# Vision tower on eight cores: the image also in transposed form, tap weights as broadcasts, chunks by channels

## The chip, the cores and the metric

One Trainium2 chip; the kernel runs on its 8 cores, two for each of the four images, and the cores do not talk to each other. Engines are called PE (TensorE, the matrix engine), DVE (VectorE), ACT (ScalarE), POOL (GpSimd) and SP (SyncE, which issues the transfers). The metric is the device time of the slowest core in microseconds (us).

## The reference, cut to what matters

```
y     = relu(batchnorm(conv1_w @ x + b))            # 1x1, 64 -> 16 channels, per pixel
wdyn  = conv2_w @ y + conv2_b                       # 9 tap weights for each pixel, the same for all channels
out   = sum over k of unfold3x3(x)[:, :, k] * wdyn[:, k]
h     = concat(cls_tok, out.reshape(b, h * w, c))   # memory order: one token is one (channel, row), its 64 features the columns
h     = h + gelu(ssm_fwd(layernorm(h))) + flip(gelu(ssm_bwd(flip(layernorm(h)))))
h     = h + expert_mlp(layernorm(h))                # 64 -> 256, gelu, top 1 of 8 experts
```
x is (4, 64, 64, 64). The state space layers are linear recurrences over 4,097 tokens with 64 complex states, run four tokens ("a quad") at a time.

## The kernel before, in words

A core computes the front of the whole image, then the outputs of its own half of the tokens (32 of the 64 channels; the odd cores work on the mirrored image). `front` holds what runs up to the recurrence, `tokens_out` the rest; each has one program per engine, in an order written out by hand, with semaphores between them.

The image lies as (half of the rows, channel) on 128 partitions and pixels along the free axis, and comes in two transfers behind `small`, the first with 320 KB. It is worked in four chunks of 8 rows in both halves, 512 columns each. For a chunk, `reduce` (L395) makes conv1 on PE, ACT's `relu` and a subtraction (`part`) make a value and its remainder, `weigh` (L404) multiplies them with `conv2`, a matrix that spreads one tap's weight over all 64 channels, into one of three PSUM banks, and DVE's `multiply` (L330) takes the product of this PSUM bank and the shifted image from SBUF. `add_up` (L413) transposes each product in four blocks and sums the nine taps in PSUM. PE runs `weigh` three taps ahead of `add_up`. `settle` (L558) copies the sum as g.h, `turn_in` (L423) multiplies it with a centring matrix (which takes the mean of a token off), `square` sums the squares, POOL's `norm` (L699 to L713) takes the root with pow and one Newton step, DVE's `scale` (L338) multiplies, `turn_out` (L433) transposes back and `keep_u` (L580) keeps u, the input of the recurrence. As a chunk is a band of rows of every channel, each chunk gives two of eight rows in every stretch of tokens, so all columns wait for the last chunk.

Beside it DVE, ACT and POOL make the matrices of the recurrence: POOL MP, MQ and M (L765 to L769), the subtraction of whole turns from angles (L773, L780), MP, MQ and N (L664, L790) and at last the low part of the expert weights, WdP (L793). DVE makes the table faded (L366).

Behind the last `keep_u`, PE enters u into the states (L818, L1012), DVE rotates, scans and rotates back (L1321 to L1377), PE adds what is within a quad (`within_forward`, `within_backward`, L1020 to L1027) and what leaves the state (`leave`, L1036), ACT takes the Gelu, and `turn_in` of tokens_out (L1064) transposes h and both directions' outputs into one sum. This goes in two items of 256 quads each; from the first `turn_in` on follow layernorm, hidden layer (L1083), gate and experts (L1161).

## Time and profile before

| | us |
|---|---|
| median of 3 runs | 135.19 (134.79 to 135.35) |
| the profiled execution's own time | 135.36 |
| its span on the slowest core | 133.6 |
| spans of the eight cores | 132.1 to 133.6 |
| PE, DVE, ACT, POOL busy | 113.7, 94.2, 55.4, 64.2 |

The span runs from the first to the last instruction of a core; the execution's time has 1.8 us more around it. Busy times of engines overlap. A matmul of fp32 data stands in the trace as two records, a transposing one as one.

### The profile page before, as it was taken

How to read it: one execution, taken by the hardware profiler on the slowest of the kernel's cores; microseconds unless marked ns; L12 is line 12 of the kernel's file. 1: busy time of each engine (PE TensorE's matmuls, PEld its weight loads, DVE VectorE, ACT ScalarE, POOL GpSimd, SP SyncE). 2: the span in 40 equal slices, each digit the busy share in tenths (PEclk: the TensorE clock that was granted, in tenths of full speed). 3: DMA queues.
4: the chain of work that ended last, by engine and by line, in shares of the span. 5: the costliest groups of instructions: out<-in, count | busy, mean ns of one | idle time of the engine just before them, and what ended most of it. 6: DMA issues, size and time to landing. Idle time of an engine off the chain costs nothing.

```text
span 133.6 us, 1954 instructions; the slowest of 8 cores (132.1 to 133.6 us)
## 1 busy us (share of the span) xinstructions
PE 113.7 (85%) x629; PEld 84.5 (63%) x629; DVE 94.2 (71%) x257; ACT 55.4 (41%) x142; POOL 64.2 (48%) x123
## 2 busy tenths in 40 slices
PE   0258999999998997999999987999799959799850
PEld 0105787996985996557878954887657628556430
DVE  4867597795667744755992558945779893979983
ACT  4369854389396195805104125511116711300000
POOL 3837899979969949340000130007333670071470
PEclk9999999999999999999999999999999999999998
DMA  4994000000000000000000000000000010010101
GB/s 73 240 287 157 0 2 2 5 0 0 2 0 0 5 0 0 0 0 5 0 0 0 0 2 0 0 5 0 0 0 0 0 39 0 5 39 0 39 2 39
DMA packets 1532, 3.18 MB, mean 24 GB/s; under 512 B 178, under 2 KB 946, under 8 KB 1522
## 3 DMA queue, kind: packets, MB, share of 16 engines
q1 hardware_dynamic: 1522, 3.06, 8.2%
q8 instruction: 5, 0.08, 0.3%
q14 instruction: 5, 0.04, 0.1%
HBM read 2.53 MB, written 0.52 MB: 23 GB/s over the span
## 4 chain that ended last, share of the span: by engine, by line
PE 64%; DVE 14%; ACT 7%; POOL 6%; issue 4%; DMA 3%; SPq 0%; POOLq 0%; DVEq 0%; ACTq 0%
PE bank L413 10%; PE bank L1161 10%; PE bank L404 7%; PE bank L818 6%; PE bank L1036 4%; DMA a_img<-in_image 3%; PE bank L395 3%; PE bank L423 3%; POOL b_guess L1574 2%; PE bank L1064 2%; PE bank L1118 2%; DVE b_stats L1385 2%; PE bank L433 2%; DVE b_half L1488 2%; PE bank L1146 2%
## 5 line engine op out<-in xcount | busy, mean ns | idle before, releaser
L330 DVE TENSOR_TENSOR a_prod<-bank,a_img 128x504 f32<-128x504 f32 (+1 forms) x36 | 24.0, 682 | 8.5 <-PE bank L404 8.3
L1161 PE MATMUL bank<-WdP,b_hid 128*128 128x512 f32 (+1 forms) x102 | 26.8, 404 | 0.0
L413 PE MATMUL bank<-consts,a_prod 128*128 128x128 f32 x144 | 22.3, 281 | 0.7 <-DVE a_prod L330 0.5
L413 PEld LDWEIGHTS bank<-consts,a_prod 128*128 128x128 f32 x144 | 18.5, 145 | 5.0 <-issue 1.6
L404 PE MATMUL bank<-a_ysb,a_conv 98*128 98x512 f32 x36 | 19.7, 559 | 2.0 <-DVE a_ysb L321 2.0
L1161 PEld LDWEIGHTS bank<-WdP,b_hid 128*128 128x128 f32 (+1 forms) x102 | 17.6, 182 | 5.0 <-issue 0.8
L1572 POOL TENSOR_SCALAR b_var<-b_mv 128x8 f32<-128x8 f32 (+1 forms) x3 | 0.7, 242 | 32.7 <-DVE b_mv L1389 32.7
L1477 DVE TENSOR_TENSOR b_ms<-bank,b_gate 128x512 f32<-128x512 f32 (+1 forms) x17 | 11.6, 685 | 1.8 <-PE bank L1161 1.3
L998 POOL TENSOR_TENSOR b_quarter<-b_half 128x256 f32<-128x256 f32 (+1 forms) x8 | 5.9, 738 | 13.2 <-DVE b_half L1488 13.0
L395 PE MATMUL bank<-a_img,small 128*96 128x512 f32 x8 | 5.9, 835 | 6.0 <-DMA a_img<-in_image 6.0
L404 PEld LDWEIGHTS bank<-a_ysb,a_conv 98*128 98x128 f32 x36 | 7.5, 212 | 4.0 <-issue 3.4
L1488 DVE TENSOR_TENSOR b_half<-b_ms 128x256 f32<-128x256 f32 (+1 forms) x17 | 8.1, 482 | 0.1
L1226 ACT ACTIVATE b_y<-bank 128x256 f32<-128x256 f32 x8 | 3.1, 383 | 11.9 <-PE bank L1036 11.9
L818 PE MATMUL bank<-u,LV 128*128 128x384 f32 (+1 forms) x32 | 7.8, 391 | 0.1
L701 POOL TENSOR_TENSOR a_guess<-a_var,minus_half 128x8 f32<-128x8 f32 (+1 forms) x5 | 7.3, 1461 | 0.4
L1036 PE MATMUL bank<-b_Z,N 128*128 128x256 f32 x32 | 7.5, 381 | 0.0
L571 ACT ACTIVATE a_sq<-bank 128x64 f32<-128x64 f32 (+1 forms) x26 | 5.4, 235 | 3.9 <-PE bank L423 3.9
L338 DVE TENSOR_TENSOR a_xn<-bank,a_factor 128x512 f32<-128x512 f32 (+1 forms) x5 | 3.0, 608 | 5.4 <-POOL a_factor L713 5.3
L1422 DVE TENSOR_TENSOR b_hid<-b_whole,b_hid 128x512 fp32r<-128x512 f32 (+1 forms) x10 | 6.6, 668 | 0.2
L580 ACT COPY u<-bank 128x512 f32<-128x512 f32 x4 | 2.5, 637 | 9.6 <-PE bank L433 9.6
L1036 PEld LDWEIGHTS bank<-b_Z,N 128*128 128x128 f32 x32 | 6.0, 190 | 0.8
L818 PEld LDWEIGHTS bank<-u,LV 128*128 128x128 f32 x32 | 4.8, 188 | 2.3 <-ACT u L580 0.7
...
## 6 DMA issues: line engine op xcount, KB each, us to landing
...
```

Of the source, the lines that this page charges most:

```text
L330: vec.tensor_tensor(prod[:, k, :, lo:hi], pW[k % NW][:].rearrange("p (r w) -> p r w", w=HW)[:, :, lo:hi], there[:, :, lo + dw:hi + dw], AL ...
L395: nc.tensor.matmul(pY[0:3 * 2 * CR], g.small[:, SMALL["conv1"]], img[:, HW + n * CH:HW + n * CH + CH], start=True, stop=True).then_inc(red ...
L404: nc.tensor.matmul(pW[k % NW][:], conv2[:, k].rearrange("y c b -> y (c b)"), ysb[n % 2][:], start=True, stop=True).then_inc(weighed, 1)
L413: last = nc.tensor.matmul(pS[:, 128 * j:128 * j + 128], prod[:, k, 2 * j:2 * j + 2, :], g.ident, is_transpose=True, start=(k == 0 and j == ...
L701: gp.tensor_tensor(y, x, g.minus_half[0:P, 0:T], ALU.pow).then_inc(newton, 1)
L818: last = nc.tensor.matmul(of_chunks(g.pV[side][t][:], first, end), g.LV[:, t, 2 * d + r, :], of_chunks(own(g.u, side, r), first, end), sta ...
L998: nc.gpsimd.tensor_tensor(to[0:P, 0:T], a[:, :, 0], a[:, :, 1], ALU.add).then_inc(adding, 1)
L1036: last = nc.tensor.matmul(pY[2 * d + r][:, q], g.N[:, n, d, slot:slot + 2, :], before(Z[n], d)[:, q], start=False, stop=(n == 1), skip_gro ...
L1161: last = nc.tensor.matmul(pE[n % NE][0:P], hid[i][value][:, h, t % 2, 128 * (t // 2):128 * (t // 2) + P], WdP[weight][:, h, :], start=(k = ...
L1422: vec.tensor_tensor(hid[i][1][:, h, par, c], whole[:, h, par, c], hid[i][0][:, h, par, c], ALU.subtract).then_inc(parted, 1)
L1477: vec.tensor_tensor(ms[n % 2][0:P].rearrange("p (e f) -> p e f", e=EX), pE[n % NE][0:P].rearrange("p (e f) -> p e f", e=EX), gate[i][0:P, ...
L1488: vec.tensor_tensor(half[k % 2][0:P, t % 2], a[:, 0], a[:, 1], ALU.add).then_inc(folded, 1)
```

## The change

- The image comes once more in transposed form: (row parity, column) on the partitions, (channel, row pair) along the free axis, as `even` and, one row shifted, `odd`, 2.1 MB more. The first form comes in four quarters, and conv1 of all pixels is made at once (`reduce` four times, then one ReLU over 128 partitions).
- Tap weights no longer pass through a spreading product. `weigh` makes the nine weights of all pixels by 12 small products into (row parity, column) partitions, `add_bias` keeps them in SBUF as `wdyn`, and `multiply` reads them as a broadcast over channels. Column shifts are made by the matrix that `add_up` transposes with (`later`, `earlier`) and by masks.
- Chunks are 16 channels each, in the order 3, 2, 0, 1 (`GROUP`): those of the other half of the tokens first, then the own ones. The sum of `add_up` already has tokens on its partitions; `settle` and the per-chunk `turn_in` go, and ACT's `moments` take sum and squares from PSUM (16 operations a chunk). The last chunk has bn_stats and bn_aggr on DVE. The centring goes into the matrices (`centre_b`).
- The state entered by the other half, the first own item and the last item are entered one after another (`enter_other`, `enter_own_first`, `enter_forward`), the scans are split in two.
- h of the own tokens stays in token layout (`h_own`): `bring_h` brings item 0's through PE, DVE adds item 1's.
- `keep_warm` issues products on a tile of ones whose result nobody reads: four of 512 columns at the start, one of 128 behind 16 of the steps. The diagonals go to ACT, the whole turns of the angles partly to DVE.

```diff
-CHUNKS = HALF_ROWS * HW // CH
...
+CHUNKS = TOKENS // (2 * CH)
...
+PAIRS = HW // 2
+CHANNELS = C // CHUNKS
...
+GROUP = (3, 2, 0, 1)
...
+ORDER = (4, 1, 7, 3, 0, 6, 5, 2, 8)
+SHIFTS = (0, -1, 1)
...
+            for n in range(4):
+                c = slice(QUARTER * n, QUARTER * (n + 1))
+                sp.dma_start(img[:, c], g.image_in[:, c]).then_inc(image_in[n], 16)
+            def rows(n):
+                sp.dma_start(even[:, n], g.even_in.rearrange("p (n c j) -> p n c j", n=CHUNKS, c=CHANNELS)[:, n]).then_inc(even_in[n], 16)
+                sp.dma_start(odd[:, n], g.odd_in.rearrange("p (n c j) -> p n c j", n=CHUNKS, c=CHANNELS)[:, n]).then_inc(odd_in[n], 16)
+            rows(0)
             sp.dma_start(g.consts[:], g.consts_in).then_inc(consts_in, 16)
...
+            rows(1)
...
+            rows(2)
+            rows(3)
...
+            vec.memset(idle[:], 1.0).then_inc(idle_made, 1)
...
+            v.wait_ge(halves, 2)
+            for d in range(2):
+                last = vec.tensor_scalar(near[:, d, :], steps4[:], fine[:, 0, d:d + 1], ROUND_INT, ALU.mult, ALU.add)
+            link(last)
...
+            for d in range(2):
+                last = vec.scalar_tensor_tensor(out=ang[:, d, :], in0=steps4[:], scalar=fine[:, 0, d:d + 1],
+                                                in1=near[:, d, :], op0=ALU.mult, op1=ALU.subtract)
...
+            def centre_b():
...
+                v.wait_ge(ssm_in, 16)
+                link(vec.tensor_reduce(B_mean[:], B, AX.X, ALU.add))
+                vec.scalar_tensor_tensor(out=Bc[:], in0=B_mean[:].unsqueeze(2).broadcast_to([128, 2 * 2, F]), scalar=-1.0 / F,
+                                         in1=B, op0=ALU.mult, op1=ALU.add).then_inc(centred, 1)
...
+            def add_bias(n):
...
+                k = slice(3 * n, 3 * n + 3)
+                found = pWd[n][:, 0:3 * PAIRS].rearrange("p (k j) -> p k j", k=3)
+                vec.scalar_tensor_tensor(out=wdyn[:, k], in0=found, scalar=g.small[:, SMALL["within"]][:, n:n + 1],
+                                         in1=g.small[:, SMALL["w2_bias"]][:, k].unsqueeze(2).broadcast_to([128, 3, PAIRS]),
+                                         op0=ALU.mult, op1=ALU.add).then_inc(biased, 1)
...
-                a = n * CH + (1 + dh) * HW
-                there = img[:, a:a + CH].rearrange("p (r w) -> p r w", w=HW)
-                vec.tensor_tensor(prod[:, k, :, lo:hi], pW[k % NW][:].rearrange("p (r w) -> p r w", w=HW)[:, :, lo:hi],
-                                  there[:, :, lo + dw:hi + dw], ALU.mult).then_inc(filtered, 1)
+                there = even[:, n] if dh == 0 else odd[:, n, :, 0:PAIRS] if dh < 0 else odd[:, n, :, 1:PAIRS + 1]
+                vec.tensor_tensor(prod[:, k], there, wdyn[:, k].unsqueeze(1).broadcast_to([128, CHANNELS, PAIRS]),
+                                  ALU.mult).then_inc(filtered, 1)
...
-                    if k == PART_AT and n == 0:
-                        part(1)
+                    if n == 0 and k % 3 == 0:
+                        add_bias(k // 3)
...
-                    if k == 1 and n != 1:
-                        scale(max(0, n - 1))
-                    if (n, k) == FINE_AT:
+                    if (n, k) == (0, 3):
+                        centre_b()
+                    if (n, k) == (0, 5):
                         fine_angles()
-                    if (n, k) == (3, 2):
+                    if (n, k) == (1, 1):
+                        scale(0)
+                    if (n, k) == (2, 1):
+                        scale(1)
+                    if (n, k) == (3, 0):
+                        scale(2)
+                    if (n, k) == (3, 7):
                         v.wait_ge(w1_high, 1)
...
+                        vec.tensor_tensor(g.W1P[1][:], g.W1[:], g.W1P[0][:], ALU.subtract)
+            v.wait_ge(added, CHUNKS * TAPS)
+            for t in range(TILES):
+                last = vec.bn_stats(last_stats[:, t, :], pS[CHUNKS - 1][:, F * t:F * t + F])
...
+            for t in range(TILES):
+                last = vec.bn_aggr(g.mv_last[:, t, :], last_stats[:, t, :])
...
+            scale(CHUNKS - 1)
...
-            scale(CHUNKS)
...
+            def keep_warm(steps, columns):
+
+                for _ in range(steps):
+                    nc.tensor.matmul(pWd[0][:, 0:columns], idle[:, 0:128], idle[:, 128:128 + columns], start=True, stop=True)
...
+                pe.wait_ge(image_in[n], 16)
+                nc.tensor.matmul(pY[2 * CR * n:2 * CR * (n + 1)], g.small[:, SMALL["conv1"]], img[:, QUARTER * n:QUARTER * (n + 1)],
...
-                nc.tensor.matmul(pW[k % NW][:], conv2[:, k].rearrange("y c b -> y (c b)"), ysb[n % 2][:],
-                                 start=True, stop=True).then_inc(weighed, 1)
+            def weigh(n):
...
+                w2 = g.small[:, SMALL["w2"]][:, 3 * BLOCKS_Y * n:3 * BLOCKS_Y * (n + 1)]
+                for j in range(BLOCKS):
+                    a = 1 + 128 * j - SHIFTS[n]
+                    last = nc.tensor.matmul(pWd[n][:, 0:3 * PAIRS].rearrange("p (m j) -> p m j", j=BLOCKS)[:, :, j], y[:, a:a + 128], w2,
+                                            start=(j == 0), stop=(j == BLOCKS - 1), skip_group_check=True)
...
+                moved = (g.ident, g.later, g.earlier)[k // 3]
...
-                for j in range(BLOCKS):
-                    last = nc.tensor.matmul(pS[:, 128 * j:128 * j + 128], prod[:, k, 2 * j:2 * j + 2, :], g.ident,
-                                            is_transpose=True, start=(k == 0 and j == 0), stop=(k == TAPS - 1 and j == BLOCKS - 1))
...
+                for b in range(BLOCKS):
+                    half, r = b // 2, b % 2
+                    part = prod[:, k].rearrange("p (h c) (a r) -> p h r c a", h=2, r=2)[:, half, r]
+                    last = nc.tensor.matmul(pS[n][:, 128 * b:128 * b + 128], part, moved, is_transpose=True,
...
-                    last = nc.tensor.matmul(pR[0:rows(p), 128 * j:128 * j + 128], tokens(p, j), g.center,
...
+            def enter_own_first():
...
+                pe.wait_ge(g.u_made, CHUNKS)
...
+                for t in range(2):
+                    for r in range(2):
+                        nc.tensor.matmul(g.pV[OWN][t][:, 0:256], g.LV[:, t, 2 * FWD + r, :], own(g.u, OWN, r)[:, 0:256],
+                                         start=(r == 0), stop=False, skip_group_check=True)
+                enter_end(nc, g, OWN).then_inc(g.entered_forward, 1)
...
+            pe.wait_ge(idle_made, 1)
+            keep_warm(4, CH)
+            for n in range(4):
+                reduce(n)
+            pe.wait_ge(idle_made, 2)
+            for n in range(3):
+                weigh(n)
+            turn_in_ends()
...
                 for k in range(TAPS):
-                    if k == 0 and n + 1 < CHUNKS:
-                        reduce(n + 1)
-                    if k + NW < TAPS:
-                        weigh(n, k + NW)
-                    elif n + 1 < CHUNKS:
-                        weigh(n + 1, k + NW - TAPS)
                     add_up(n, k)
-                    if (n, k) == (0, 3):
+                    if n < 2 and k < 8:
+                        keep_warm(1, 128)
+                    if (n, k) == (1, 2):
...
+                    if (n, k) == (2, 2):
+                        turn_out(1)
...
+                    if (n, k) in ((2, 6), (2, 7)):
+                        enter_other(True, k - 6)
+                    if (n, k) == (3, 1):
+                        turn_out(2)
...
+                    if (n, k) in ((3, 6), (3, 7)):
+                        enter_other(False, k - 6)
...
-            turn_in(CHUNKS)
...
-            turn_out(CHUNKS)
...
+            enter_own_first()
+            token_matrices()
+            turn_out_last()
...
-                nc.scalar.copy(g.h[:, n, :], pS[:]).then_inc(settled, 1)
...
+            def moments(p):
+
+                act.wait_ge(added, p * TAPS)
...
+                for t in range(TILES):
+                    last = nc.scalar.activation(where[:, t, :], pS[p - 1][:, F * t:F * t + F], ACT.Copy,
+                                                accum_out=total[p % 2][:, t:t + 1])
...
+                for t in range(TILES):
+                    last = nc.scalar.activation(sq[:, t, :], pS[p - 1][:, F * t:F * t + F], ACT.Square, scale=-float(F),
+                                                bias=total[p % 2][:, t:t + 1], accum_out=var[p % 2][:, t:t + 1])
...
+            round_off(part_turn, whole_turn, rounded_again)
+            moments(1)
...
-            for n in range(1, CHUNKS):
-                settle(n - 1)
...
+            keep_u(3)
+            act.wait_ge(counted, 1)
+            nc.scalar.copy(g.h_own[0][:].rearrange("p t f -> p (t f)"), pS[3][:]).then_inc(g.h_kept, 2)
+            act.wait_ge(w_out, 4)
+            nc.scalar.copy(g.KI[:].rearrange("p d i k -> p (d i k)"), pM[:]).then_inc(g.ki_made, 1)
+            keep_u(4)
...
-            link(gp.memset(N[:], 0.0))
...
+            gp.memset(N[:, :, FWD, 0, :], 0.0)
+            link(gp.memset(N[:, :, BWD, SLOTS, :], 0.0))
...
+            pool.wait_ge(centred, 1)
...
+            gp.tensor_tensor(four(MP, 2), over(Bd[:, :, 0, :], 2), fan(k_(4)), ALU.mult)
...
-            gp.tensor_tensor(diag[:], g.ident.unsqueeze(1).broadcast_to([128, 2, 128]), D.unsqueeze(2).broadcast_to([128, 2, 128]),
-                             ALU.mult).then_inc(diag_made, 1)
...
             norm(1)
             pool.wait_ge(rounded_again, 2)
             gp.tensor_tensor(part_turn[:], part_turn[:], near[:], ALU.subtract).then_inc(turns_made, 1)
...
+            norm(2)
             tt(four(MP, 4), over(Cs[:, 0:2].rearrange("p i d f -> p (i d) f"), 4), fan4(Pc), ALU.mult)
-            part(3)
-            norm(2)
             tt(four(MQ, 4), over(Cs[:, 1:3].rearrange("p i d f -> p (i d) f"), 4), fan4(Qc), ALU.mult)
+            norm(3)
...
-            norm(3)
+            pool.wait_ge(counted, 2)
+            gp.tensor_scalar(g.var_last[:], g.mv_last[:, :, 1], LN_EPS, None, ALU.add).then_inc(g.last_newton, 1)
+            pool.wait_ge(g.last_newton, 1)
+            gp.tensor_tensor(g.guess_last[:], g.var_last[:], g.minus_half[:], ALU.pow).then_inc(g.last_newton, 1)
             pool.wait_ge(wd_high, 1)
             gp.tensor_tensor(g.WdP[1][:], g.Wd, g.WdP[0][:], ALU.subtract)
-            norm(4)
...
+        def bring_h():
+
+            pe.wait_ge(h_kept, 2)
+            pe.wait_ge(freed_forward, 2)
+            nc.tensor.matmul(pTurn[0][:], g.ident, g.h_own[0][:].rearrange("p t f -> p (t f)"), start=True, stop=False,
+                             skip_group_check=True)
...
-        enter_own(0)
+        first_end()
         pe.wait_ge(end_kept, 2)
-        within_forward()
-        within_backward(0)
+        within(FWD, 1, True)
+        enter_forward(0)
+        enter_back(0)
+        within(FWD, 0, False)
+        pe.wait_ge(g.u_made, 5)
+        within(BWD, 0, True)
+        bring_h()
         leave(FWD, 0)
         leave(BWD, 0)
         turn_in(0)
-        within_backward(1)
-        enter_own(1)
         leave(FWD, 1)
+        within(BWD, 1, False)
+        enter_back(1)
         turn_out(0)
         hide_whole(0)
...
+        def fade_tables():
...
         def state_other():
...
+            for t in range(2):
+                last = vec.scalar_tensor_tensor(out=g.faded_product[:, t], in0=pV[OTHER][t][:], scalar=-1.0 if t else 1.0,
+                                                in1=g.faded[:, t], op0=ALU.mult, op1=ALU.mult, accum_out=g.sums[:, t:t + 1])
...
+            vec.tensor_tensor(z_other[:], g.sums[:, 0:1], g.sums[:, 1:2], ALU.add).then_inc(summed_up, 1)
...
             cos, sin = (g.tab[:, BWD, t, 1:2] for t in range(2))
...
+            if i == 1:
+                v.wait_ge(h_kept, 1)
+                vec.tensor_tensor(hs[i][:], pTurn[i][:].rearrange("p (t f) -> p t f", f=F), g.h_own[i][:], ALU.add).then_inc(summed_h, 1)
...
         vec.memset(Z[1][:, FWD, 0:1], 0.0)
-        rotate_forward(0, CHUNKS - 1)
+        fade_tables()
         state_other()
-        rotate_forward(CHUNKS - 1, CHUNKS)
-        scan_forward()
-        v.wait_ge(scanned, 1)
+        rotate_forward(1, 1)
+        last_scale()
+        scan_forward(1, 1)
+        states(FWD, 1)
+        rotate_forward(2, 0)
+        scan_forward(2, 0)
         states(FWD, 0)
+        v.wait_ge(state_made, 1)
         scan_backward(0)
         states(BWD, 0)
-        states(FWD, 1)
```

## Rows read from the trace of the kernel before

**Rows 1.** The page, part 1: busy time, share of the span and instructions.

```profile
PE 113.7 (85%) x629; PEld 84.5 (63%) x629; DVE 94.2 (71%) x257; ACT 55.4 (41%) x142; POOL 64.2 (48%) x123
```

**Rows 2.** Instructions of DVE in order of time: start us, us, engine, line.

```profile
11.28 1.28 DVE L330 TENSOR_TENSOR a_prod<-bank,a_img 128x504 f32<-128x504 f32 x2 [0.95 <-PE bank L404]
...
26.94 1.45 DVE L345 SCALAR_TENSOR_TENSOR a_part_turn<-a_steps,a_fine,a_ang 128x513 f32<-128x513 f32 x2
...
52.37 2.85 DVE L366 TENSOR_TENSOR faded<-fade,tab 128x512 f32<-128x512 f32 x2
...
86.36 0.69 DVE L1422 TENSOR_TENSOR b_hid<-b_whole,b_hid 128x512 fp32r<-128x512 f32 x1
...
92.44 0.22 DVE L1442 TENSOR_TENSOR b_gl<-b_gl,b_gs 128x64 f32<-128x64 f32 x1
...
107.50 1.83 DVE L1422 TENSOR_TENSOR b_hid<-b_whole,b_hid 128x512 fp32r<-128x512 f32 x2
```

**Rows 3.** Instructions of PE in order of time, the last `add_up`.

```profile
50.25 1.47 PE L413 MATMUL bank<-consts,a_prod 128*128 128x128 f32 x12
```

**Rows 4.** The chain that ended last, in order of time: start us, us, what.

```profile
5.96 2.00 PE bank L395 x2
...
15.50 0.85 PE bank L413 x4
...
20.25 0.24 PE bank L404
20.49 0.44 PE bank L413 x4
...
21.61 0.86 PE bank L395 x2
...
53.16 0.89 PE bank L423 x8
...
61.63 0.64 ACT u L580
...
69.39 3.45 PE bank L1036 x16
72.85 1.32 PE bank L1064 x12
...
82.81 1.88 PE bank L1090 x16
...
88.78 1.16 DVE b_stats L1385 x8
89.97 0.66 DVE b_mv L1389 x8
```

**Rows 5.** Windows: us, busy us of the five engines, PEclk, DMA share, GB/s.

```profile
6.00:8.00 2.00, 2.00 (x3) 0.41 (x4) 1.90 (x5) 0.01 (x1) 1.75 (x3) 1.00 1.00 288
```

**Rows 6.** Instructions of ACT in order of time, the ReLU.

```profile
7.99 0.77 ACT L550 ACTIVATE a_yf<-bank,a_bn 32x512 f32<-32x512 f32 x1 [3.48 <-PE bank L395]
```

**Rows 7.** Instructions of POOL in order of time.

```profile
18.25 1.26 POOL L765 TENSOR_TENSOR a_MP<-a_ssm,a_coef 128x640 f32<-128x640 f32 x1
...
22.32 0.60 POOL L769 TENSOR_TENSOR a_M<-a_MP,a_MQ 128x64 f32<-128x64 f32 x2
...
31.30 2.38 POOL L780 TENSOR_TENSOR a_part_turn<-a_part_turn,a_near 128x1026 f32<-128x1026 f32 x1
33.63 2.34 POOL L664 TENSOR_TENSOR a_MP<-a_ssm,a_Pc 128x1280 f32<-128x1280 f32 x1
...
51.68 2.39 POOL L793 TENSOR_TENSOR WdP<-ffn,WdP 128x1024 fp32r<-128x1024 f32 x1
...
91.10 1.66 POOL L1574 TENSOR_TENSOR b_guess<-b_var,minus_half 128x8 f32<-128x8 f32 x1
...
107.72 1.05 POOL L998 TENSOR_TENSOR b_quarter<-b_half 128x256 f32<-128x256 f32 x1 [0.80 <-DVE b_half L1488]
```

**Rows 8.** L330, `multiply`, all instructions: min, median, max in ns.

```profile
L330 DVE TENSOR_TENSOR a_prod<-bank,a_img x36: 660/683/693, 11.3 to 47.8; 128x504 f32<-128x504 f32 x24, 128x512 f32<-128x512 f32 x12
```

635 lines of the change are left out of this document (279 added, 356 removed).

## The prediction

> **What bounds the kernel now.** I read the busy times first, then the chain in order of time, then the instructions of VectorE and GpSimd in order of time. TensorE is busy for 85% of the span [rows 1], and the chain is mostly TensorE's. Two stages matter here, since all behind the first `turn_in` of the second half stays as it is.
>
> The multiply stage runs from the first product at 11.28 [rows 2] to the last `add_up`: the last three of them (12 transposes) stand together from 50.25 and end at 51.7 [rows 3]. Each of its 36 steps costs TensorE one spreading product of `weigh`, 0.24 us, and four transposes, 0.44 us, which follow each other without a gap [rows 4]. So TensorE sets 0.67 us per tap. VectorE's product is 0.68 us long and could start every 0.60 us (two in 1.28) [rows 2]: VectorE is only a little less full.
>
> The second stage begins when u of the last chunk is kept at 62.3 (61.63 and 0.64). From there TensorE works without a gap until the last `leave` ends at 72.85, and `turn_in(0)` ends at 74.2 [rows 4]. What comes behind it takes 135.36 - 74.2 us and is nearly untouched, so I compare the end of `turn_in(0)`.
>
> **Start of the multiply stage.** Before, the first product needs one image piece of 320 KB, one `reduce` and two activations. After, `reduce` needs four quarters, 1.05 MB, behind 84 KB of small. The first piece and small are 0.42 MB, and `reduce` starts on them at 5.96 [rows 4]; at 288 GB/s [rows 5] the further 0.71 MB up to the fourth quarter take 2.5 us more: 8.5. `keep_warm(4, 512)` starts near 1.5 behind a memset. A product of 512 columns costs 2.0 us at the start of the kernel and 0.86 us later [rows 4]: TensorE's two levels, 1.2 and 2.4 GHz. Its four end between 7.3 (the rise comes on the way) and 8.3. Four `reduce` then take 3.4 us at the high level, 6.8 us at the low one. I take the high one, since four dense products stand ahead: 11.3. ReLU adds 0.77 [rows 6], the first `weigh`, four products of few columns, 0.94 (eight such take 1.88) [rows 4], `add_bias` 0.25. First product: 13.4, bounds 12 and 17. VectorE's own prelude (an estimate: the small operations up to the turns by 7.5, then three us for `near`, its addition and `ang`, by 1.45 us for two operations of 513 elements [rows 2]) ends near 10.5, hidden behind the image and `reduce`; it costs something only if it lasted 2 us longer.
>
> **VectorE in the multiply stage.** The products now take both inputs from SBUF. A free operation of 512 elements with two SBUF inputs lasts 0.69 us (L1422), as the product with a PSUM input does [rows 2]. So the product does not become cheaper: 36 x 0.61 = 22.0 us. Beside them stand `add_bias` 3 x 0.25, `centre_b` 0.9 (two passes over 256 elements, half of 0.69 and a start each), `fine_angles` 1.45, `scale` 0.3 and twice 0.61, and the subtraction of W1P 0.4: 5.0 us. VectorE alone would need 27.0 us, TensorE 0.44 us per tap plus 0.22 for `keep_warm(1, 128)` in two chunks (0.89/4) [rows 4] and some 7 us of other matrices, about 27 as well, mostly side by side. So a stage of 24 us of transposes and spreading on TensorE becomes one that VectorE bounds, and 13.4 + 27.0 would end it near 41.
>
> **What the two SBUF inputs cost.** This decides. At 52.37 two such operations (L366) start while GpSimd runs the 2.39 us subtraction of WdP, 51.68 to 54.07. They take 2.85 us, not 1.29: the first ends at 54.62, 0.55 us behind GpSimd [rows 2, 7]. At 107.50 two L1422 take 1.83 us, not 1.29; the second waits for a GpSimd operation that came in at 107.72 and ends at 108.77 [rows 2, 7]: GpSimd gets its turn between two of VectorE's. All 36 products with a PSUM input stay between 660 and 693 ns [rows 8], though GpSimd is busy in most of that stage. So each long GpSimd operation under the products costs VectorE its length less some 0.07 us. These are: MP to M0, 18.25 to 22.92, 4.67 us; the subtraction of whole turns, 2.38; MP and MQ of N, 2.34 each [rows 7]. They follow `centre_b`, `norm(1)` and `norm(2)`, each of which has its input within the stage. Sum 11.7, less 0.3, gives 11.4. The many 0.2 us operations I price at 0.5 together; GpSimd's own chain grows by some 0.4 us at each of them, which puts N past the last product. If VectorE won every turn instead, it would itself wait in `scale(1)` and `scale(2)` for GpSimd's late `norm`, and end within 1 us of the same time.
>
> The Trainium skill (SBUF — State Buffer, "SBUF: two separate sides") says that the pair of ports is an exclusive lock for a whole instruction, and counts a VectorE operation with two SBUF inputs among those that need it. The trace agrees for the long operations: 54.62 behind 54.07. Taken for every instruction, the rule would have GpSimd's pow hold the port too, and the sum would be rival D's, 4 us more; the row at 92.44 (below) speaks against that part of it.
>
> Last `add_up`: 13.4 + 27.0 + 11.4 + 0.5 + 0.5 = 52.8, before 51.7.
>
> **From the last add_up to the resumed stream of TensorE.** Gone are the copy of h, `turn_in(4)` (0.89), Square and the reduction, together about 2.8 us; added is `bn_stats` and `bn_aggr`, 1.8 us (1.16 and 0.66) [rows 4]. But the last two items are now serial: `scale(3)` 0.69, `turn_out` 0.60, u 0.64, `enter_own_first` with its end 2.3, end at +6.1; `rotate_forward` 1.2; `last_scale` 1.3; `turn_out_last` 0.6; u 0.64; the two end copies 0.3 and the hops. GpSimd puts the WdP subtraction (2.39) right behind the last root (1.66, and 0.3 ahead of it) [rows 7], from +3.8 to +6.2, and the two-input operations of `state_other` stand behind it: 0.6 us more. Sum 11.1 us, before 10.6 (51.7 to 62.3).
>
> **TensorE's stream.** Eight entering and nine `within` products of 256 columns at 3.45/8 us are 7.3 us, `bring_h` 0.86, the two `leave` 3.45 [rows 4]: 11.6 us, before 10.5 (parts of the KI work were done earlier, under the wait for u). Then the last Gelu and four transposes, 0.9 us; before 1.3 us. The scans of VectorE (some 5 us) are hidden behind it.
>
> **Sum.** 52.8 + 11.1 + 11.6 + 0.9 = 76.4 against 74.2: +2.2 us. In the later part ScalarE's `rest(1)` goes and VectorE adds h (0.69), and four transposes (0.44) go: zero. 135.36 + 2.2 = 137.6 for a run like the profiled one, which is 0.17 us above the median of the runs: I forecast 137.4.
>
> **Rivals.**
> - A: the port costs the products nothing. Against it stand L366 and L1422; for it that the products read a broadcast row. Then the last `add_up` is at 41.4, the tail without its 0.6, and `turn_in(0)` ends at 64.4: 125.4 us. This lies on the other side, and more generally the sign turns if fewer than 9.8 us are left of the 12.0. Chance 0.14.
> - B: half of the port's price, since GpSimd's own operands of MP and MQ are broadcasts and may leave gaps. No row shows such a gap. 137.4 - 6 = 131.4 us. Chance 0.13.
> - C: TensorE's clock falls. Cold, four transposes take 0.85 us instead of 0.44 [rows 4], the level of 1.2 GHz against 2.4. Before, each tap has 0.24 us of products with data; after, chunks 0 and 1 have 0.22 of `keep_warm`, but chunks 2 and 3 nothing, and stalls lengthen each tap. Cold in the first two chunks, a tap is 0.85 + 0.43 = 1.28 us, 23.0 us for 18 where VectorE would need 19.5: 141. Cold all the stage, it is 150. Chance 0.15.
> - D: GpSimd's pow also holds the port, three of them under the products at 1.66: +4 us, or the first product only comes at 17: 141.5. Against the first: at 92.44 a two-input operation runs in 0.22 us inside the pow of 91.10 to 92.76 [rows 2, 7]. Chance 0.08.
> The forecast itself has 0.50, with 134 to 140.5 as its own range: its sign hangs on a difference of 2.2 us between sums of some 25.
>
> The Trainium skill (TensorE: Matmul & The Clock Gate, "Part 4: PE-mode transpose") says that transposes don't count as work for the clock; that is rival C's mechanism, for which it speaks. The trace of before mixes both kinds and doesn't separate them.
>
> **Numbers.** The range of 130.5 to 142.5 leaves out A and the worse half of C. 0.5% (0.7 us) is about what these runs can tell from no change. Faster: A, nearly all of B (0.12), and 0.10 from the forecast's lower edge, 0.36. Same: 0.08. Slower: the rest, 0.56.
>
> **What would show it.** Products of about 0.68 us alone, but some 1.8 to 2.9 us where a long GpSimd operation stands beside them; GpSimd's 640 element operations longer than 1.26; VectorE full from 13 to 52 and TensorE with gaps; four transposes in 0.44. The forecast is wrong if the products stay at 0.68 throughout, if the last `add_up` ends before 48, or if four transposes take 0.85 us for long.

## The result and the profile after

The changed kernel takes 146.31 us (median of 4 runs, 146.03 to 147.91), the kernel before 135.24 in the same setting: ratio 1.086, 95% interval 1.077 to 1.096. The forecast was 137.4 with a range up to 142.5. The sign came out, by luck (see "Why the prediction was wrong"); the size did not. The profiled execution took 146.43 us, its slowest core has a span of 144.7, its eight cores 138.6 to 144.7 (132.1 to 133.6 before). Medians, here and below, are over all runs of a kernel; ratios go by its fast runs, in which no die lags behind the other at a lower clock. Where each stretch ends (before: [rows 2 to 4]):

| us | before | forecast | after |
|---|---|---|---|
| first product | 11.3 | 13.4 | 12.3 |
| last `add_up` ends | 51.7 | 52.8 | 56.7 |
| TensorE's stream resumes | 62.3 | 63.9 | 71.5 |
| end of `turn_in(0)` | 74.2 | 76.4 | 84.6 |
| from there to the end of the execution | 61.2 | 61.2 | 61.8 |

The page of the kernel after, its busy times (beside [rows 1]) and the granted clock in 40 slices of 3.6 us:

```profile
PE 120.2 (83%) x623; PEld 91.9 (64%) x623; DVE 103.7 (72%) x271; ACT 48.2 (33%) x173; POOL 66.5 (46%) x121
...
PEclk9999699599999869755899999999999999999995
```

TensorE's busy time grew, though its spreading products went: the idle products of `keep_warm` take 12.6 us, and it runs at 1.2 GHz (slices of 5) from 25.3 to 28.9 and from 61.5 to 68.7. The products of the kernel after, by form (beside [rows 8]; busy us, mean ns, idle time before them):

```profile
L363 DVE TENSOR_TENSOR a_prod<-a_odd,a_wdyn 128x512 f32<-128x512 f32 x24 | 22.3, 958 | 1.1 <-DMA a_odd<-in_odd 1.1
...
L363 DVE TENSOR_TENSOR a_prod<-a_even,a_wdyn 128x512 f32<-128x512 f32 x12 | 10.4, 865 | 0.1
```

VectorE in order of time, kernel after (beside [rows 2]), and under it GpSimd (beside [rows 7]):

```profile
20.02 2.77 DVE L363 TENSOR_TENSOR a_prod<-a_even,a_wdyn 128x512 f32<-128x512 f32 x1
22.71 2.75 DVE L363 TENSOR_TENSOR a_prod<-a_odd,a_wdyn 128x512 f32<-128x512 f32 x2
...
35.38 0.69 DVE L374 TENSOR_TENSOR a_xn<-bank,a_factor 128x512 f32<-128x512 f32 x1 [2.99 <-POOL a_factor L718]
35.99 2.23 DVE L363 TENSOR_TENSOR a_prod<-a_odd,a_wdyn 128x512 f32<-128x512 f32 x1
...
43.38 0.69 DVE L374 TENSOR_TENSOR a_xn<-bank,a_factor 128x512 f32<-128x512 f32 x1 [0.94 <-POOL a_factor L718]
43.99 4.94 DVE L363 TENSOR_TENSOR a_prod<-a_odd,a_wdyn 128x512 f32<-128x512 f32 x2
...
53.06 0.42 DVE L394 TENSOR_TENSOR W1P<-W,W1P 128x256 fp32r<-128x256 f32 x1 [1.12 <-ACT W1P L653]
53.41 0.69 DVE L363 TENSOR_TENSOR a_prod<-a_odd,a_wdyn 128x512 f32<-128x512 f32 x1
56.77 1.15 DVE L397 BATCH_NORM_STATS2 a_last_stats<-bank 128x6 f32<-128x64 f32 x8 [2.67 <-PE bank L442]
```

```profile
19.77 1.25 POOL L762 TENSOR_TENSOR a_MP<-a_Bc,a_coef 128x640 f32<-128x640 f32 x1
20.99 1.25 POOL L673 TENSOR_TENSOR a_MQ<-a_Bc,a_coef 128x640 f32<-128x640 f32 x1
...
31.09 1.36 POOL L706 TENSOR_SCALAR a_var<-a_var 128x8 f32<-128x8 f32 x1 [5.45 <-ACT a_sq L588]
...
35.31 2.37 POOL L771 TENSOR_TENSOR a_part_turn<-a_part_turn,a_near 128x1026 f32<-128x1026 f32 x1
...
43.31 2.33 POOL L673 TENSOR_TENSOR a_MP<-a_ssm,a_Pc 128x1280 f32<-128x1280 f32 x1
45.72 2.66 POOL L673 TENSOR_TENSOR a_MQ<-a_ssm,a_Qc 128x1280 f32<-128x1280 f32 x1
```

The reader sees the port of the prediction at work, the one that VectorE needs for a second SBUF input and that GpSimd's operations use: a product that should last 0.68 us ends 0.5 us behind GpSimd's long operation (22.79 behind 22.24, 38.22 behind 37.68, 48.93 behind 48.38). It sees a second thing that the forecast left out: VectorE idle for 2.99, 0.94 and 1.12 us ahead of `scale(1)`, `scale(2)` and W1P. In the tail, TensorE of the kernel after in order of time:

```profile
59.22 0.74 PE L457 MATMUL bank<-consts,a_xn 128*128 128x128 f32 x4 [1.96 <-DVE a_xn L374]
60.63 3.78 PE L531 MATMUL bank<-u,LV 128*128 128x256 f32 x8 [0.68 <-ACT u L598]
64.34 1.01 PE L806 MATMUL bank<-uC,carry 64*128 64x1 f32 x4
65.28 1.22 PE L491 MATMUL bank<-N,a_M 128*128 128x128 f32 x4
...
71.54 1.13 PE L998 MATMUL bank<-u,KI 128*128 128x256 f32 x4 [0.30 <-ACT b_end_raw L1266]
```

The four entering products of 256 columns (two records each) take 3.78 us here and 1.99 at the high clock (below). From 65.28 to 69.92 `token_matrices` follow. But this is the slowest core. Behind the same two waits these products take 3.78 us in four of the eight cores, 2.93 to 3.68 in three, and in core 3, whose clock does not fall there, 1.99:

```profile
57.59 0.66 PE L457 MATMUL bank<-consts,a_xn 128*128 128x128 f32 x4 [1.96 <-DVE a_xn L374]
58.92 1.99 PE L531 MATMUL bank<-u,LV 128*128 128x256 f32 x8 [0.68 <-ACT u L598]
```

The metric is the slowest core, so it pays for a fall that most of the cores have.

### The profile page after: what moved, and what is told of

It is laid out like the page before. It is cut to its first block, busy times and chain, and to the rows that moved or that the text cites. A ratio compares the mean times of both kernels' runs of the same rounds, so it can differ in the third digit from the quotient of the medians.

```text
span 144.7 us, 1964 instructions; the slowest of 8 cores (138.6 to 144.7 us)
## 1 busy us (share of the span) xinstructions
PE 120.2 (83%) x623; PEld 91.9 (64%) x623; DVE 103.7 (72%) x271; ACT 48.2 (33%) x173; POOL 66.5 (46%) x121
## 3 DMA queue, kind: packets, MB, share of 16 engines
q1 hardware_dynamic: 2962, 5.24, 13.4%
## 4 chain that ended last, share of the span: by engine, by line
PE 49%; DVE 22%; DMA 7%; POOL 6%; ACT 6%; issue 6%; SPq 2%; POOLq 0%; DVEq 0%; ACTq 0%
PE bank L1148 9%; PE bank L442 8%; DMA a_odd<-in_odd 7%; DVE a_prod L363 7%; PE bank L1009 4%; PE bank L531 3%; PE bank L491 3%; POOL b_guess L1595 2%; PE bank L998 2%; ACT a_sq L588 2%; PE bank L413 2%; PE bank L1105 2%; DVE b_stats L1402 2%; PE bank L1034 2%; DVE b_half L1506 2%
## 5 line engine op out<-in xcount | busy, mean ns | idle before, releaser
L442 PE MATMUL bank<-consts,a_prod 128*128 128x128 f32 x144 | 25.8, 317 | 5.6 <-DVE a_prod L363 4.5
L442 PEld LDWEIGHTS bank<-consts,a_prod 128*128 128x128 f32 x144 | 21.9, 209 | 7.9 <-DVE a_prod L363 6.3
L363 DVE TENSOR_TENSOR a_prod<-a_odd,a_wdyn 128x512 f32<-128x512 f32 x24 | 22.3, 958 | 1.1 <-DMA a_odd<-in_odd 1.1
L413 PE MATMUL bank<-a_idle 128*128 128x128 f32 (+1 forms) x40 | 12.6, 416 | 1.6 <-DVE a_y L284 1.6
L1495 DVE TENSOR_TENSOR b_ms<-bank,b_gate 128x512 f32<-128x512 f32 (+1 forms) x17 | 11.6, 685 | 1.8 <-PE bank L1148 1.3
L413 PEld LDWEIGHTS bank<-a_idle 128*128 128x128 f32 x40 | 8.0, 240 | 4.1 <-issue 2.5
L363 DVE TENSOR_TENSOR a_prod<-a_even,a_wdyn 128x512 f32<-128x512 f32 x12 | 10.4, 865 | 0.1
L588 ACT ACTIVATE a_sq<-bank,a_total 128x64 f32<-128x64 f32 x24 | 7.2, 325 | 0.1
L706 POOL TENSOR_SCALAR a_var<-a_var 128x8 f32<-128x8 f32 (+1 forms) x4 | 2.6, 643 | 8.7 <-ACT a_sq L588 8.6
L1217 ACT ACTIVATE b_y<-bank 128x256 f32<-128x256 f32 x8 | 3.0, 386 | 10.8 <-PE bank L1009 10.8
L970 POOL TENSOR_TENSOR b_res<-b_eighth,b_hs 128x128 f32<-128x128 f32 (+1 forms) x8 | 3.6, 447 | 4.7 <-DVE b_hs L1512 4.3
L588 ACT ACTIVATION_READ_ACCUMULATOR a_sq<-bank,a_total 128x1 f32 x24 | 5.2, 217 | 0.0
## 6 DMA issues: line engine op xcount, KB each, us to landing
consts<-in_consts SPq DMA_DIRECT2D x1, 324.0 KB, 11.2
a_ssm<-in_ssm SPq DMA_DIRECT2D x1, 320.0 KB, 11.7
```

Of the source, the lines that this page charges most:

```text
L363: vec.tensor_tensor(prod[:, k], there, wdyn[:, k].unsqueeze(1).broadcast_to([128, CHANNELS, PAIRS]), ALU.mult).then_inc(filtered, 1)
L413: nc.tensor.matmul(pWd[0][:, 0:columns], idle[:, 0:128], idle[:, 128:128 + columns], start=True, stop=True)
L442: last = nc.tensor.matmul(pS[n][:, 128 * b:128 * b + 128], part, moved, is_transpose=True, start=(k == 0 and b == 0), stop=(k == TAPS - 1 ...
L588: last = nc.scalar.activation(sq[:, t, :], pS[p - 1][:, F * t:F * t + F], ACT.Square, scale=-float(F), bias=total[p % 2][:, t:t + 1], accu ...
L1495: vec.tensor_tensor(ms[n % 2][0:P].rearrange("p (e f) -> p e f", e=EX), pE[n % NE][0:P].rearrange("p (e f) -> p e f", e=EX), gate[i][0:P, ...
```

## The experiments

The first seven kernels of the table change one thing in the changed kernel (no_port two), the others combine such edits. The table gives each kernel's median and its ratio to the kernel before, with the 95% interval.

| kernel | us | ratio |
|---|---|---|
| psum_taps | 141.24 | 1.044 (1.041 to 1.047) |
| short_pool | 143.06 | 1.058 (1.056 to 1.060) |
| no_port | 140.61 | 1.042 (1.037 to 1.047) |
| warm_tail | 142.09 | 1.051 (1.048 to 1.054) |
| later_scale | 144.85 | 1.069 (1.064 to 1.074) |
| held_transfers | 146.83 | 1.088 (1.083 to 1.094) |
| no_idle_products | 146.15 | 1.077 (1.072 to 1.083) |
| all_three | 137.13 | 1.011 (1.007 to 1.015) |
| trio_no_warm | 135.63 | 1.002 (0.999 to 1.005) |
| no_port_warm_tail | 138.51 | 1.022 (1.019 to 1.025) |
| five_edits | 134.92 | 0.996 (0.993 to 1.000) |
| six_edits | 135.16 | 0.997 (0.994 to 1.000) |
| five_no_idle | 131.53 | 0.970 (0.964 to 0.975) |
| five_no_idle_later | 137.38 | 1.015 (1.010 to 1.020) |
| five_no_idle_cold_tail | 135.08 | 0.996 (0.994 to 0.999) |

### The port

**psum_taps.**

```diff
-        wdyn = sb("wdyn", [128, TAPS, PAIRS])
+        wdyn = g.bank[3][:, 128:128 + TAPS * PAIRS].rearrange("p (k j) -> p k j", j=PAIRS)
-        pS = (g.bank[6], g.bank[4], g.bank[3], g.bank[6])
+        pS = (g.bank[6], g.bank[4], g.bank[2], g.bank[6])
```

> The only change to the changed kernel: the tap weights (wdyn) are written to a PSUM bank (bank 3) and the 36 products read them there, so that each product has one input from SBUF and one from PSUM, as before the change; the third chunk's sum moves to bank 2, and the hidden matrices are made in bank 5. Theory 1 (the two SBUF inputs wait for GpSimd's long operations): all 36 products last 660 to 700 ns, none 2 us or more; GpSimd's 640-element operations stay near 1.25 us and its small ones fall back to 0.2; the 8.9 us that the products now last beyond 0.68 go, of which some 2 are taken back by waits for the chain that makes the factors: the last add_up comes near 50 instead of 56.7, and the time is 139 to 141 us. Rival (the products are slow because they read a broadcast row, or because transfers write SBUF beside them): they stay at a mean of 0.87 and 0.96 us, and the time stays at 146. Rival (TensorE's clock is what bounds the stage): the products are short but add_up comes no more than 2 us earlier, 144 us.

Measured: 141.24 us, theory 1. The products by form (core 1):

```profile
L363 DVE TENSOR_TENSOR a_prod<-a_odd,bank 128x512 f32<-128x512 f32 x24 | 15.5, 676 | 0.0
L363 DVE TENSOR_TENSOR a_prod<-a_even,bank 128x512 f32<-128x512 f32 x12 | 8.1, 678 | 0.1
```

32.7 us of products became 23.6. And VectorE in order of time, where `fine_angles` (L333, two SBUF inputs, 1.41 us in the kernel after) now meets GpSimd's MP and MQ, and W1P the wait that the products had covered:

```profile
17.30 3.34 DVE L333 SCALAR_TENSOR_TENSOR a_part_turn<-a_steps,a_fine,a_ang 128x513 f32<-128x513 f32 x2
...
48.64 0.42 DVE L394 TENSOR_TENSOR W1P<-W,W1P 128x256 fp32r<-128x256 f32 x1 [3.55 <-ACT W1P L653]
```

So 9.1 us less of products gave 5.1 us of time: `fine_angles` takes 1.9 us more, and the waits ahead of `scale(1)`, `scale(2)` and W1P, 2.99, 0.94 and 1.12 us in the kernel after, are 3.03, 2.17 and 3.55 here.

**short_pool.**

```diff
-            gp.tensor_tensor(M[:], four(MP, 2), four(MQ, 2), ALU.subtract)
+            gp.tensor_tensor(M[:, :, :, 0:FEW], four(MP, 2), four(MQ, 2), ALU.subtract)
```

> The changed kernel with the taps left in SBUF, but GpSimd's operations for MP, MQ, M, M0 and N done on 8 of the 64 columns (the rest of M, M0 and N is zero, cleared by VectorE at the start), so that their matrices are wrong and their time is short; the subtraction of whole turns keeps its full size. Theory 1 (VectorE's two-SBUF products wait only for GpSimd's long operations): all products last 0.68 us but the one beside the subtraction of whole turns, which still takes some 2.2; their mean falls from 0.87 and 0.96 to some 0.7 and 0.75; the time is 139 to 141 us, as with the taps in PSUM. Rival (two SBUF inputs, a broadcast row or transfers make the products long by themselves): means stay at 0.87 and 0.96, the time near 146.

Measured: 143.06 us, and the means fell to 683 and 781 ns with both inputs still in SBUF. VectorE in order of time; the longest product stands beside the one operation that kept its size:

```profile
33.04 2.23 DVE L367 TENSOR_TENSOR a_prod<-a_odd,a_wdyn 128x512 f32<-128x512 f32 x1
35.19 0.68 DVE L367 TENSOR_TENSOR a_prod<-a_even,a_wdyn 128x512 f32<-128x512 f32 x1
```

Reading two SBUF inputs, one of them a broadcast row, costs nothing by itself; GpSimd's operations beside it do, the shortened ones a little too (two products at 20.62 take 2.01 us, not 1.28). The time is 2 us above the expectation: VectorE waits 5.07 us for W1P in this trace. That ScalarE's chain, which makes it, took over is a reading of this wait and was not tried.

**no_port.** `fine_angles()` is also moved ahead of the loop over the chunks.

> The changed kernel with its tap weights in PSUM and fine_angles ahead of the first product, so that no two-SBUF-input operation of VectorE is left beside GpSimd's MP to M0. Theory 1 (the port costs 8.9 us of VectorE's time, of which the run with the taps in PSUM gave back 5.1, since fine_angles took over the wait of 3.6 us): the stage becomes shorter by up to another 3.6 us, the waits for the factors ahead of scale(1) and scale(2) take part of it, and the time is 138 to 140 us. Rival (TensorE or the factor chain already bounds the stage): fine_angles is short, but the time stays within 1 us of 141.2.

Measured: 140.61 us, inside the rival's bound and not theory 1's main case. `fine_angles` takes 1.42 us at 10.62, the products 680 ns; the interval overlaps that of psum_taps, and the five runs of no_port lie between 138.44 and 141.65 us, so what this step alone brings can't be told. What came sooner was in part waited for: 3.31, 1.91 and 3.83 us ahead of `scale(1)`, `scale(2)` and W1P.

### The clock in the tail

**warm_tail.**

```diff
+            for _ in range(2):
+                nc.tensor.matmul(g.bank[4][:], idle[:, 0:128], idle[:, 128:128 + CH], start=True, stop=True)
             turn_out(CHUNKS - 1)
+            nc.tensor.matmul(g.bank[4][:, 0:256], idle[:, 0:128], idle[:, 128:128 + 256], start=True, stop=True)
             enter_own_first()
```

> The only change to the changed kernel: two dense products of 512 columns on idle data ahead of the fourth turn_out, where TensorE waits for bn_stats and scale(3), and one of 256 columns behind it, where it waits for u. Theory 1 (the tail is long because the granted clock stands at 1.2 GHz from 60 to 70 us): enter_own_first falls from 3.8 to 1.8 us, token_matrices from 4.6 to 2.6, and the time falls by 3 to 4 us, to 142.5 to 143. Rival (the tail waits for last_scale and the end copies, TensorE has slack): the two groups get shorter and the resumed stream starts no more than 1 us earlier, 145.5 us. Rival (so little dense work does not raise the clock): both groups stay as they are and the time is 146 to 147.

Measured: 142.09 us, 4.2 less, theory 1 and a little more. TensorE in order of time; the idle products are L569 and L571:

```profile
55.51 1.98 PE L569 MATMUL bank<-a_idle 128*128 128x512 f32 x4
57.53 0.66 PE L457 MATMUL bank<-consts,a_xn 128*128 128x128 f32 x4
58.03 0.60 PE L571 MATMUL bank<-a_idle 128*128 128x256 f32 x2
58.87 1.99 PE L531 MATMUL bank<-u,LV 128*128 128x256 f32 x8 [0.24 <-ACT u L601]
...
65.46 1.13 PE L1001 MATMUL bank<-u,KI 128*128 128x256 f32 x4 [0.30 <-ACT b_end_raw L1269]
```

From the last `add_up` (54.98) to the resumed stream it is 10.5 us; after the change it was 14.8, forecast 11.1. With these products the granted clock is 1.00 in all eight cores from 56 us to 72.

**five_no_idle_cold_tail** takes these products out of the best kernel (below).

> The kernel with five edits and no idle products, without the dense products in its tail too, so that no idle product is left behind the start. Theory 1 (a TensorE that waits 2.0 us for scale(3) and 0.7 us for u drops to 1.2 GHz, whatever came ahead): enter_own_first takes 3.8 us, token_matrices 4.6, and the time is 3 to 4.5 us above 131.5: 134.5 to 136. Rival (with the dense last chunk ahead of it the clock holds): 131 to 132 us.

Measured: 135.08 us against 131.53, 3.6 more. Here TensorE had worked with no gap above 0.15 us from 15.5 to 44.8, and still dropped behind the same two waits:

```profile
46.71 1.12 PE L455 MATMUL bank<-consts,a_xn 128*128 128x128 f32 x4 [1.96 <-DVE a_xn L374]
48.50 3.78 PE L529 MATMUL bank<-u,LV 128*128 128x256 f32 x8 [0.67 <-ACT u L594]
```

So the cold tail is a cost of its own. Here too it is not in every core: with the same waits the entering products take 3.78 us in four cores, 3.25 to 3.50 in three, and 1.99 in core 3, whose clock stays at 1.00. What else decides whether the clock falls, these runs don't show.

**no_port_warm_tail.**

> The taps in PSUM, fine_angles ahead of the first product, and the dense idle products in the tail. If the port and the tail's clock are separate costs, this is 4.2 us below the 140.6 us of the kernel without the last of them: 136 to 137 us, which leaves 1 to 2 us over the kernel before for order, transfers and the larger chain of TensorE. If the clock fell only because of the stalls that the port made, the idle products now bring less than 1 us: 140.

Measured: 138.51 us, 2.1 less than no_port, between the two expectations. `enter_own_first` took 1.99 us, but TensorE then waited 1.09 us for `xn_last`, and the start of the resumed stream, up to the second half of the entering products, ran colder (4.8 us from 60.07 where the warm_tail kernel needs 3.1). The trace shows why `xn_last` came late, and it is the port again: `b_z_other`, with two SBUF inputs, stands ahead of it and ends with GpSimd's subtraction of WdP, in 1.79 us for 0.89 in warm_tail.

```profile
54.16 1.79 DVE L1320 TENSOR_TENSOR b_z_other<-sums 128x1 f32<-128x1 f32 x1
```

```profile
53.57 2.36 POOL L789 TENSOR_TENSOR WdP<-ffn,WdP 128x1024 fp32r<-128x1024 f32 x1
```

### Waits, transfers, idle products

**later_scale.** `scale(1)` from (2, 1) to (2, 4), `scale(2)` from (3, 0) to (3, 3), and:

```diff
-                if k == 0 and n >= 2:
-                    pe.wait_ge(normed, 1 + (1 if n == 2 else 2))
+                if k == 0 and n == 3:
+                    pe.wait_ge(normed, 2)
```

> The only change to the changed kernel: scale(1) and scale(2) stand three products later in VectorE's order, with turn_out(1), turn_out(2), the carry matrices and the far entering products moved behind them, and the third and fourth chunk's first add_up wait only for the bank that they write. Theory 1 (VectorE's idle 2.99 and 0.94 us ahead of scale(1) and scale(2) are waits that the order makes): both waits fall below 0.3 us, the last add_up comes 2.5 to 4 us earlier and the time is 142.5 to 144. Rival (the chain of moments and norm is the bound, and the work that was waited for only moves): VectorE's idle time comes back ahead of the last products or of W1P, and the time falls by less than 1 us, above 145.3.

Measured: 144.85 us, 1.5 less, between the two. The second wait is gone, the first is as long as before, three products later (core 5, in order of time):

```profile
37.23 0.69 DVE L374 TENSOR_TENSOR a_xn<-bank,a_factor 128x512 f32<-128x512 f32 x1 [2.99 <-POOL a_factor L718]
```

The port explains it, in the other direction. The first operation of `norm(1)`, 8 elements and 0.20 us long by itself, gets its turn only when the products in front of `scale(1)` have ended (34.24):

```profile
30.78 3.53 POOL L706 TENSOR_SCALAR a_var<-a_var 128x8 f32<-128x8 f32 x1 [4.49 <-ACT a_sq L588]
34.39 1.67 POOL L708 TENSOR_TENSOR a_guess<-a_var,minus_half 128x8 f32<-128x8 f32 x1
```

What VectorE then waits for is the rest of `norm(1)`. In all_three (below), with the same order and the taps in PSUM, `scale(1)` has no wait. In three of the eight cores here it has none either: the turns fall differently.

**held_transfers.** `sp.wait_ge(image_in[3], 16)` ahead of the transfer of ssm, `sp.wait_ge(odd_in[0], 16)` ahead of the second chunk's rows.

> The only change to the changed kernel: SyncE's queue waits for the last image quarter before it issues the transfer of ssm, and for the first odd rows before that of the second chunk's rows and all behind. Theory 1 (odd[0] and consts come late because the transfers issued behind them take part of the bandwidth; odd[0] needs 10.6 us from issue to landing): odd[0] lands before 13 us, consts before 14, VectorE's 1.07 us wait for it and TensorE's 1.55 us wait for consts go, and the time falls by 1 to 2 us, to 144.5 to 145.3. Rival (what follows in the multiply stage, the factor chain and GpSimd's long operations, takes the gain back): landing earlier, but the last add_up within 0.5 us of 56.7 and the time at 146. Rival (the held rows of the second chunk are then late): VectorE waits for them near 21 us, and the time is 147 or more.

Measured: 146.83 us, no gain (the first rival). consts and ssm came in 7.4 and 4.0 us from issue in place of 11.2 and 11.7, an image piece in 7.1 in place of 5.1; but ssm was issued at 10.07, not at 4.64, and so landed only some 2 us sooner.

**no_idle_products.** `keep_warm(1, 128)` is left out.

> The only change to the changed kernel: the products of 128 idle columns behind the add_ups of the first two chunks are left out. Theory 1 (after the run with three edits: the clock falls behind a TensorE that stood idle for several us, and transposes hold it as well as products do): the clock by windows stays about as it is, low behind the stalls near 16, 26 and 48 us and in the tail, VectorE still sets the stage, and the time stays within 1 us of 146.3. Rival (the prediction's: transposes do not count, the idle products hold the clock in the first two chunks): the clock stands at 0.5 there throughout, four transposes take 0.85 us against a product of 0.61, and the time is 148 to 151.

Measured: 146.15 us, the time of theory 1; no time is lost. The clock is lower, though: the cores' means are 0.888 to 0.930, in place of 0.911 to 0.975.

**trio_no_warm**, the same in the kernel with three edits (next part):

> The kernel with the three edits (taps in PSUM, later scales, warm tail), without the products of 128 idle columns that follow each add_up of the first two chunks. Theory 1 (transposes alone do not hold TensorE's clock): the granted clock of the first two chunks, 1.00 from 20 us on with them, falls to 0.5 to 0.7 there, four transposes take 0.85 us, two chunks of 18 taps at 0.85 us fall behind VectorE's 0.61 us and the time rises by 2 to 5 us over the 137.1 us of that kernel. Rival (transposes hold the clock as products do; the idle products only cost 0.22 us each): the clock stays at 1.00 and the time falls by 0.5 to 2 us, since TensorE is then less full.

Measured: 135.63 us against 137.13, the rival. TensorE gains its 0.22 us per step; on the slowest core the clock is low in one slice, behind an idle time of 4.79 us that `fine_angles` made, and from 28 us on it is 1.00 in all eight.

### Together

**all_three** is psum_taps, later_scale and warm_tail.

> The three edits together. If port, order and the tail's clock are three separate costs, the gains add up to some 12 us at most, less 2 where the first two overlap: 135 to 137 us, which is the kernel before within 1%. If one of them only hides behind another (one chain bounds all), the time is near that of the best single edit, 139 to 141 us. With products of 0.61 us each VectorE would end the 36 products near 43 us; if TensorE's add_ups still run in part at 1.2 GHz (0.85 us for four transposes), the last of them comes at 47 or later.

Measured: 137.13 us, 9.2 less of the 10.8 that the three bring alone: nearly separate costs. VectorE in order of time, what is left of its waits:

```profile
15.13 1.28 DVE L363 TENSOR_TENSOR a_prod<-a_odd,bank 128x512 f32<-128x512 f32 x2 [2.26 <-DMA a_odd<-in_odd]
...
47.20 0.42 DVE L394 TENSOR_TENSOR W1P<-W,W1P 128x256 fp32r<-128x256 f32 x1 [3.27 <-ACT W1P L656]
```

**five_edits** adds the early `fine_angles` and W1P behind WgP.

> The three edits and two more: fine_angles stands ahead of the first product (where VectorE waits for the image) in place of behind the sixth, and the subtraction of W1P stands behind that of WgP in place of ahead of the last product. Theory 1: fine_angles, which has two SBUF inputs and was held for 3.5 to 5 us by GpSimd's MP to M0, takes 1.4 us ahead of the stage; VectorE's wait of 3.3 us for W1P goes and the last product comes near 42 us; the last add_up, at 49.4 before, comes 1 to 3 us earlier, limited by TensorE, and the time is 134 to 136 us. Rival (TensorE is what ends the stage at 49.4; VectorE's waits cost nothing): the last add_up within 0.5 us of before and the time at 137.

> The five edits and the held transfers. In the kernel with three edits VectorE waits 2.3 us for odd[0] and TensorE for consts until 16.0. If the stage is a chain from its first product, this kernel is 1 to 2 us below the one with five edits, 133 to 134.5 us and so faster than the kernel before; if TensorE's own work bounds the stage from 16 us on, the gain is what consts lands earlier, about 1 us; if the held rows come late, it is slower than with five edits.

Measured: 134.92 and 135.16 us. VectorE now waits 5.03 and 5.04 us for TensorE's last `add_up`: TensorE is the bound again. The held transfers again bring nothing.

**five_no_idle** leaves out `keep_warm(1, 128)` as well.

> The five edits without the 16 pairs of idle products in the first two chunks. With the five edits VectorE waits 5.0 us for TensorE's last add_up, so TensorE's work sets the stage: without 16 times 0.22 us (some at 0.43) of idle products the last add_up comes 2 to 3.5 us earlier and the time is 132 to 133.5 us, faster than the kernel before by 1.5 to 2.5%. Rival (the waits for the factors set it instead): 1 us or less, 134 us. Rival (without them the clock falls): 136 us or more.

Measured: 131.53 us, 3.0% below the kernel before. TensorE in order of time, and two windows of the same core (busy us and instructions of the five engines, granted clock, DMA share, GB/s):

```profile
15.35 7.79 PE L440 MATMUL bank<-consts,a_prod 128*128 128x128 f32 x48
23.07 0.22 PE L455 MATMUL bank<-consts,a_xn 2*128 2x2 f32 x1
23.22 2.91 PE L440 MATMUL bank<-consts,a_prod 128*128 128x128 f32 x20
```

```profile
16.00:20.00 4.00, 4.00 (x28) 4.00 (x27) 3.93 (x9) 1.97 (x2) 3.47 (x8) 0.76 0.95 194
20.00:24.00 4.00, 3.96 (x28) 3.51 (x28) 4.00 (x8) 2.77 (x23) 2.71 (x4) 1.00 0.42 149
```

From 15.35 to 25.96 TensorE does nothing but transposes, one of them small, and in this stretch its clock rises to 2.4 GHz and stays. All eight cores stand at 1.00 from 20 us to 76.

**five_no_idle_later** has `scale(1)` at (2, 7), `scale(2)` at (3, 4).

> As the one with five edits and no idle products, but with scale(1) three products later again and scale(2) one, and what hangs on them on TensorE moved behind. If VectorE's wait of 3.2 us ahead of scale(1) then counts, this is 1 to 2 us faster than that one; if TensorE is still the bound, the same within 0.5 us; if the work that is moved piles up at the end of the stage, slower by 1 us.

Measured: 137.38 us, 5.9 more, far outside what was expected. The stage itself ends 1.5 us later (bn_stats at 45.30, not 43.76). With that the subtraction of WgP falls beside GpSimd's subtraction for N, `b_z_other` beside that of WdP, `xn_last` comes late, TensorE idles and drops. VectorE, then TensorE, in order of time:

```profile
47.90 1.46 DVE L403 TENSOR_TENSOR WgP<-ffn,WgP 128x16 fp32r<-128x16 f32 x1
...
52.37 1.79 DVE L1317 TENSOR_TENSOR b_z_other<-sums 128x1 f32<-128x1 f32 x1
```

```profile
56.81 0.66 PE L463 MATMUL bank<-consts,xn_last 128*128 128x128 f32 x4 [2.17 <-DVE xn_last L1390]
...
61.18 3.48 PE L979 MATMUL bank<-u,LV 128*128 128x256 f32 x8
```

These entering products take 1.89 us in five_no_idle. Port, idle time, clock: the same chain as in the changed kernel, in small. It is read from the trace; no run takes one of these links away.

## Why the prediction was wrong

- **First product**, forecast 13.4, is at 12.32; that `reduce` runs at the high level was right. Not foreseen: `odd` of the first chunk lands 1.07 us too late (in this core; the seven others do not wait for it).
- **VectorE's own work**, 27.0 us, held: 12.3 + 27.0 + 9.1 for the port + 6.1 of idle time (1.07, 2.99, 0.94, 1.12) is 54.5, and the last product ends at 54.1.
- **The port**, forecast 11.4 + 0.5: mechanism right, in rows and by taking away either side. Measured 9.1 us on the products: the sum takes each GpSimd operation at its whole length, but the subtraction of whole turns (35.31) and MP of N (43.31) begin while `scale(1)` and `scale(2)`, which read PSUM, still run. N's subtraction (53.52) came too late to touch the products, as the text had it. Rivals A and B (none, half) fell. Rival D's pow fell too: at 40.17 a pow runs 1.98 us beside products of 0.68. The small GpSimd operations wait in turn, longer than the "turn between two of VectorE's" and the 0.4 us each that the text gave them: 1.36 us for the one at 31.09, 3.53 in later_scale, 0.20 with the taps in PSUM.
- **The step that failed first is the sum "13.4 + 27.0 + 11.4 + 0.5 + 0.5"**: it gives VectorE no idle time. The text itself named the chain behind `scale(1)`, as an alternative to the products' loss. It comes on top: `moments(1)`, 4.3 us of ScalarE, and `norm(1)`, 4.3 us with GpSimd's waits, end 3 us behind the product ahead of `scale(1)`, the second of the third chunk; 1.16 us of this is the port's (1.36 for 0.20 at 31.09); with the taps in PSUM the products end sooner and the wait is 3.03 us all the same. And TensorE, whose 27 us were called "mostly side by side", still had 2.6 us of work behind the last product, where the sum has 0.5. This puts the last `add_up` at 56.7, not 52.8.
- **The sign is luck.** The text says that it turns if fewer than 9.8 us are left of the port's 12.0. With 12.3 for the first product and 9.1 for 11.4, and all other terms as they stand, its sum gives some 134 us (an estimate), below the kernel before. It is slower by the terms that the sum left out, the idle time, TensorE's rest and the cold tail.
- **From the last add_up to the stream**, forecast 11.1: 14.8. Warm, the same work takes 10.5 (warm_tail), so the sum was near at 2.4 GHz and the level was wrong. Rival C had the mechanism, with 0.15, but placed it in the multiply stage, by what TensorE's cold steps take beyond VectorE's (23.0 for 19.5 us), and never in the tail, where TensorE waits twice (1.96 and 0.68 us) ahead of `enter_own_first` and `token_matrices`, which all lie on the path: a miss of 3.7 us.
- **TensorE's stream**, forecast 11.6, is 11.9 (71.54 to 83.46). **Behind it** 1.1, not 0.9, and 0.6 in the later part, forecast zero.
- **The range**, up to 142.5, holds the port and the milder case of rival C (141). It leaves out the idle time and the cold tail, which come on top of the port. The warning signs "products of 1.8 to 2.9 us beside a long GpSimd operation" and "four transposes at 0.85 us" both came: 0.85 in three stretches (15.7 to 18.3, 25.9 to 28.8, 49.0 to 50.7). Of the second, eight transposes:

```profile
25.64 1.92 PE L442 MATMUL bank<-consts,a_prod 128*128 128x128 f32 x8
```

- The Trainium skill (TensorE: Matmul & The Clock Gate, "Part 4: PE-mode transpose") has transposes not count as work for the clock. By that rule five_no_idle would have run its first two chunks at the low level; there the granted clock rises to 1.00 during transposes, and leaving out the idle products costs no time in three kernels. The measurement decides against it here. TensorE stood idle ahead of the falls, but idle time alone does not explain them: in the kernel before, it stands idle for 2.0 us ahead of the first `weigh` in all eight cores and the clock stays at 1.00 in each, and core 3 of the changed kernel does not fall in the tail. Whether the kind of work beside the idle time counts stays open.
- The Trainium skill (SBUF — State Buffer, "SBUF: two separate sides") on the exclusive port agrees, with 22.79 behind 22.24 and 2.23 us beside the one operation of full size in short_pool; for the pow it does not, as above.

Not settled: which part of the 1.5 us of later_scale is VectorE's wait and which TensorE's, why holding the transfers brings nothing, and why the same waits lower the clock in most cores and not in all.
